# Sixteen-head attention: the outputs' turn and output product are issued behind the selectors, and the division behind the maximum

**Trace summary.** The page is one execution under the profiler, slowest core; times in us unless marked ns, Lnnn a source line. Parts: engine busy times, 40 slices in busy tenths (PEclk is TensorE's granted clock), DMA queues, the critical chain, the costliest instruction groups (busy, mean ns, idle before and its releaser), DMA issues. The chain is left out here.

```text
span 1965.0 us, 47525 instructions
## 1 busy us (share of the span) xinstructions
PE 1564.3 (80%) x17091; PEld 1013.5 (52%) x17098; DVE 1476.6 (75%) x3615; ACT 1191.9 (61%) x2318; POOL 148.8 (8%) x164
## 2 busy tenths in 40 slices
PE   6779999999999755078999899973199569999465
PEld 4546666666665532035666466653088436665233
DVE  6778777787787668877777689966299676666678
ACT  4565555555555538847777587752089556665376
POOL 0000000000000000000000000006656400000000
PEclk9879999999999868589999899985599889999755
DMA  7249600000000200000012000001122310000000
GB/s 281 50 99 200 95 0 0 0 0 0 0 0 0 76 6 1 0 7 17 13 30 71 1 3 3 2 2 44 60 65 78 106 44 12 7 12 2 1 12 32
DMA packets 74972, 70.26 MB, mean 36 GB/s; under 512 B 8672, under 2 KB 65890, under 8 KB 74411
## 3 DMA queue, kind: packets, MB, share of 16 engines
q1 hardware_dynamic: 70063, 57.47, 12.0%
q0 software_dynamic: 4544, 8.47, 1.3%
q10 hardware_dynamic: 192, 1.98, 0.2%
HBM read 40.16 MB, written 28.66 MB: 35 GB/s over the span
## 5 line engine op out<-in xcount | busy, mean ns | idle before, releaser
L917 PE MATMUL banks<-E_XT,arena 128*128 (+1 forms) x1536 | 374.5, 380 | 7.8 <-ACTq L837 7.8
L847 ACT ACTIVATE E_H<-E_h 128x512 f16<-128x512 f32 x256 | 161.3, 630 | 225.0 <-DVE E_h L875 225.0
L875 DVE SCALAR_TENSOR_TENSOR E_h<-banks,E_act_out 128x512 f32<-128x512 f32 x256 | 176.3, 689 | 108.5 <-ACT E_act_out L856 104.4
L937 PEld LDWEIGHTS banks<-arena,E_H 128*128 128x128 f16 x3072 | 186.7, 98 | 76.2 <-DVE E_H L881 30.8
L937 PE MATMUL banks<-arena,E_H 128*128 128x128 f16 x3072 | 213.4, 219 | 8.3 <-DVE E_H L881 8.3
L917 PEld LDWEIGHTS banks<-E_XT,arena 128*128 128x128 f16 x1536 | 140.0, 98 | 130.3 <-ACTq L837 7.9
L1978 DVE TENSOR_REDUCE X_neg_max<-banks 128x8 f32<-128x960 f32 x128 | 148.0, 1157 | 45.9 <-PE banks L2159 45.6
L881 DVE SCALAR_TENSOR_TENSOR E_H<-E_h,E_H 128x512 f16<-128x512 f32 x256 | 174.4, 681 | 0.0
L856 ACT ACTIVATE E_act_out<-banks 128x512 f32<-128x512 f32 x256 | 148.4, 580 | 0.0
L1885 ACT ACTIVATE X_PT<-banks 120x1024 f32<-120x1024 f32 x64 | 65.6, 1025 | 56.1 <-PE banks L2178 56.0
L1631 PE MATMUL banks<-wide,G_WT_down 128*128 128x512 f32 x48 | 23.6, 633 | 80.2 <-DVE wide L1586 80.2
(11 more groups left out here) (412 smaller groups left out, 3566.0 us busy)
## 6 DMA issues: line engine op xcount, KB each, us to landing
by_expert<-wide SPq DMA_DIRECT2D x1, 16770.0 KB, 95.5
E_xt<-by_expert SPq DMA_DIRECT2D x39, 130.0 KB, 2.2
wide<-results SPq DMA_DIRECT2D x8, 512.0 KB, 4.8
L_ctxT<-in_ctxT SPq DMA_DIRECT2D x16, 240.0 KB, 3.1
X_ctxT<-in_ctxT SPq DMA_DIRECT2D x16, 240.0 KB, 2.6
X<-in_x SPq DMA_DIRECT2D x4, 512.0 KB, 4.8
arena<-in_L_ffn_w_gate SPq DMA_DIRECT2D x8, 256.0 KB, 3.6
arena<-in_L_ffn_w_up SPq DMA_DIRECT2D x8, 256.0 KB, 4.0
```

The lines of the kernel that those rows point to most:

```text
L847: nc.scalar.activation(H[:, u % 2, 0, :], h[:, u % 2, :], ACT.Copy, scale=H_UP).then_inc(h_high.sem, 1)
L875: nc.vector.scalar_tensor_tensor(out=h[:, t % 2, :], in0=c.bank[2 + t % 2][:, :], scalar=1 / (X_UP * W_UP), in1=act_out[:, t % 2, :], op0= ...
L917: last = nc.tensor.matmul(bank[:, :], W[:, e, w_part, at:at + 128], XT[:, x_part, bass.ds(turn.i * TOK, TOK)], start=(k == 0), stop=(k == 2))
L937: last = nc.tensor.matmul(c.bank[6 + e % 2][:, b * D:(b + 1) * D], H[:, u % 2, h_part, b * S:(b + 1) * S], W[:, e % E, w_part, D_COLS + f ...
```

**Old kernel.**

| what | value |
| --- | --- |
| time, median of 3 (lowest to highest) | 1975.47 us (1970.56 to 1978.23) |
| profiled execution: its time, its span | 1966.78 us, 1965.0 us |
| TensorE matmul busy over the span | 1564.3 us (80%) |
| VectorE busy | 1476.6 us (75%) |
| ScalarE busy | 1191.9 us (61%) |
| maxima, X layers (L1978, 128 of them) | 148.0 us, 1157 ns each |
| exponentials, X layers (L1882 and L1885) | 71.4 + 65.6 us, 1115 and 1025 ns each |

**Reference program.**

```python
Q, K, V = proj(query, Wq, bq), proj(key_value, Wk, bk), proj(key_value, Wv, bv)
scores = jnp.einsum('bhqd,bhkd->bhqk', Q, K) / scale
attn = jax.nn.softmax(jnp.where(m, -1e9, scores), axis=-1)
ctx = jnp.einsum('bhqk,bhkd->bhqd', attn, V).transpose(0, 2, 1, 3).reshape(B, SQ, D_MODEL)
out = jnp.einsum('bsd,ed->bse', ctx, Wo) + bo
```

**Change tried.** In `many_heads`, nothing is added to or taken from the arithmetic; the order on three engines and one place in PSUM change.

- TensorE: the output product, the turn of the outputs (`O_TURNED`) and the turn of a finished batch (`OUT_TURNED`) go from the head of the step, ahead of the turned maxima and the scores, to behind the selectors. The turned maxima go behind the scores.
- The turned maxima (`NEG_TURNED`) go from the bank of the value product's output to the bank of the turned outputs (`TAIL`). So the output product and the turn now wait for ScalarE's copy of the turned maxima (`negT_made`), and the turned maxima wait until VectorE has read the outputs (`out_made`, `added`); the value product no longer waits for `negT_made`.
- ScalarE: the copy of a turned batch goes from the head of the step to behind the copy of the outputs.
- VectorE: the maximum and its two parts go ahead of the division and the addition of the result.

```diff
-        OUT_TURNED, NEG_TURNED = OT_BANK[:, 2 * S:3 * S], OT_BANK[:, 3 * S:4 * S]
+        OUT_TURNED, NEG_TURNED = OT_BANK[:, 2 * S:3 * S], TAIL[:, 3 * S:4 * S]
...
# ScalarE
-                    b, turned = slot.batch(t, 6), slot.runs(t - 1)
-                    if turned:
+                    if slot.runs(t - 1):
                         act.wait_ge(neg_turned.sem, slot.at(neg_turned, t - 1))
-                    if b is not None:
-                        act.wait_ge(out_turned.sem, slot.at(out_turned, b))
-                        act.wait_ge(o_done.sem, slot.at(o_done, b - 2))
-                        nc.scalar.activation(outT[:, b % 2, :], OUT_TURNED, ACT.Copy).then_inc(outT_made.sem, 1)
-                    if turned:
                         nc.scalar.activation(negT[:, (t - 1) % 2, :], NEG_TURNED, ACT.Copy).then_inc(negT_made.sem, 1)
...
                         nc.scalar.activation(OT[:, u % 2, :], OT_BANK[:, 0:2 * S], ACT.Copy).then_inc(oT_made.sem, 1)
+                    b = slot.batch(t, 6)
+                    if b is not None:
+                        act.wait_ge(out_turned.sem, slot.at(out_turned, b))
+                        act.wait_ge(o_done.sem, slot.at(o_done, b - 2))
+                        nc.scalar.activation(outT[:, b % 2, :], OUT_TURNED, ACT.Copy).then_inc(outT_made.sem, 1)
...
# VectorE: this block stood behind the division and the addition, and now stands ahead of them
+                    if slot.runs(t):
+                        dve.wait_ge(scored.sem, slot.at(scored, t))
...
+                        nc.vector.tensor_reduce(neg_max[:, :], by_head.rearrange("q i (g k) -> q i g k", g=GROUPS), AX.X,
+                                                ALU.max, negate=True).then_inc(maxed.sem, 1)
...
+                        nc.vector.tensor_copy(neg_parts[:, :, 0:HALF], four).then_inc(high_part.sem, 1)
...
+                        nc.vector.tensor_tensor(neg_parts[:, :, HALF:2 * HALF], four, neg_parts[:, :, 0:HALF], ALU.subtract
+                                                ).then_inc(low_part.sem, 1)
                     u = t - 4
                     if slot.runs(u):
...
# TensorE: behind the scores of t (the output product, the turns and the turned maxima stood ahead of them)
                         last.then_inc(scored.sem, 1)
+                    if slot.runs(t - 1):
+                        pe.wait_ge(low_part.sem, slot.at(low_part, t - 1))
+                        if slot.runs(t - 2):
+                            pe.wait_ge(negT_made.sem, slot.at(negT_made, t - 2))
+                        if slot.runs(t - 5):
+                            pe.wait_ge(out_made.sem, slot.at(out_made, t - 5))
+                        if slot.batch(t - 1, 7) is not None:
+                            pe.wait_ge(added.sem, slot.at(added, slot.batch(t - 1, 7)))
+                        nc.tensor.matmul(NEG_TURNED, neg_parts[:, :, :].rearrange("q f w -> q (f w)"), c.ident16[:, :],
+                                         start=True, stop=True, skip_group_check=True).then_inc(neg_turned.sem, 1)
...
                         last.then_inc(shifted_down.sem, 1)
+                    b = slot.batch(t, 7)
+                    if b is not None:
+                        pe.wait_ge(outT_made.sem, slot.at(outT_made, b))
+                        if slot.runs(t - 1):
+                            pe.wait_ge(negT_made.sem, slot.at(negT_made, t - 1))
...
+                        nc.tensor.matmul(RESULT, outT[:, b % 2, :], c.w(n + "_wo"), start=True, stop=False)
...
+                    u = t - 4
+                    if slot.runs(u):
+                        pe.wait_ge(oT_made.sem, slot.at(oT_made, u))
+                        if slot.runs(t - 1):
+                            pe.wait_ge(negT_made.sem, slot.at(negT_made, t - 1))
+                        pe.wait_ge(out_made.sem, slot.at(out_made, u - 1))
...
+                        for i in range(2):
+                            last = nc.tensor.transpose(O_TURNED[:, i * S:(i + 1) * S], OT[:, u % 2, i * S:(i + 1) * S], c.w("ident"))
+                        last.then_inc(o_turned.sem, 1)
+                    b = slot.batch(t, 6)
+                    if b is not None:
+                        pe.wait_ge(out_made.sem, slot.at(out_made, 2 * b + 1))
+                        nc.tensor.transpose(OUT_TURNED, out[:, b % 2, :, :].rearrange("q h d -> q (h d)"), c.w("ident")
+                                            ).then_inc(out_turned.sem, 1)
                     u = t - 3
                     if slot.runs(u):
...
                         pe.wait_ge(oT_made.sem, slot.at(oT_made, u - 1))
-                        if slot.runs(t - 1):
-                            pe.wait_ge(negT_made.sem, slot.at(negT_made, t - 1))
-                        elif slot.batch(t, 6) is not None:
-                            pe.wait_ge(outT_made.sem, slot.at(outT_made, slot.batch(t, 6)))
+                        if slot.batch(t - 1, 6) is not None:
+                            pe.wait_ge(outT_made.sem, slot.at(outT_made, slot.batch(t - 1, 6)))
```

More of the change, by code:

```diff
@@ L1955, in run @@
                         low_parts(slot, slot.trail(t - 1))
+                    if slot.runs(t):
+                        dve.wait_ge(scored.sem, slot.at(scored, t))
+                        by_head = S_BANKS.rearrange("q (i w) -> q i w", i=2)[:, :, 0:GROUPS * NK]
+                        if slot.s > 1 or t:
+                            dve.wait_ge(low_part.sem, slot.at(low_part, t - 1))
+                        nc.vector.tensor_reduce(neg_max[:, :], by_head.rearrange("q i (g k) -> q i g k", g=GROUPS), AX.X,
+                                                ALU.max, negate=True).then_inc(maxed.sem, 1)
+                        if slot.s == 1 and t == 0:
+                            dve.wait_ge(parts_clear, 1)
+                        four = neg_max[:, :].unsqueeze(1).broadcast_to([S, 4, HALF])
+                        dve.wait_ge(neg_turned.sem, slot.at(neg_turned, t - 1))
+                        dve.wait_ge(maxed.sem, slot.at(maxed, t))
+                        nc.vector.tensor_copy(neg_parts[:, :, 0:HALF], four).then_inc(high_part.sem, 1)
+                        dve.wait_ge(high_part.sem, slot.at(high_part, t))
+                        nc.vector.tensor_tensor(neg_parts[:, :, HALF:2 * HALF], four, neg_parts[:, :, 0:HALF], ALU.subtract
+                                                ).then_inc(low_part.sem, 1)
                     u = t - 4
@@ L1974, in run @@
                                                 ).then_inc(added.sem, 1)
[L1975 to L1988, removed]
                     if done is not None:
@@ L2092, in run @@
                 for t in range(slot.steps):
[L2093 to L2103, removed]
@@ L2162, in run @@
                         last.then_inc(scored.sem, 1)
+                    if slot.runs(t - 1):
[8 more added lines that the diff above has]
+                                         start=True, stop=True, skip_group_check=True).then_inc(neg_turned.sem, 1)
+                    u = t - 2
+                    if mask == "pairs" and slot.runs(u):
+                        pe.wait_ge(exped.sem, slot.at(exped, u - 1))
+                        at = (slot.turn * QUAD + u // 2) * NK
+                        for i in range(2):
+                            nc.tensor.matmul(ST_BANKS[0:NK, i * 512:(i + 1) * 512].rearrange("k (g q) -> k g q", g=GROUPS),
+                                             shut[:, at:at + NK], c.ident16[:, :].unsqueeze(1).broadcast_to([S, GROUPS, S]),
+                                             start=True, stop=False, skip_group_check=True)
                     u = t - 2
@@ L2181, in run @@
                         last.then_inc(shifted_down.sem, 1)
+                    b = slot.batch(t, 7)
[3 more added lines that the diff above has]
+                            pe.wait_ge(negT_made.sem, slot.at(negT_made, t - 1))
+                        if slot.runs(t - 5):
+                            pe.wait_ge(out_made.sem, slot.at(out_made, t - 5))
+                        pe.wait_ge(added.sem, slot.at(added, b - 1))
+                        nc.tensor.matmul(RESULT, outT[:, b % 2, :], c.w(n + "_wo"), start=True, stop=False)
+                        if slot.s == 1 and b == 0:
+                            pe.wait_ge(bo_made, 1)
+                        nc.tensor.matmul(RESULT, c.ones16[0:3, :], bo_parts[:, :], start=False, stop=True
+                                         ).then_inc(o_done.sem, 1)
+                    u = t - 4
[4 more added lines that the diff above has]
+                        pe.wait_ge(out_made.sem, slot.at(out_made, u - 1))
+                        if slot.batch(t - 1, 7) is not None:
+                            pe.wait_ge(added.sem, slot.at(added, slot.batch(t - 1, 7)))
+                        for i in range(2):
+                            last = nc.tensor.transpose(O_TURNED[:, i * S:(i + 1) * S], OT[:, u % 2, i * S:(i + 1) * S], c.w("ident"))
[5 more added lines that the diff above has]
```

(1 more changed line is left out.)

**Forecast.** TensorE was taken to bound the three sixteen-head layers, with VectorE nearly level in the middle one. Gains of about 15, 6 and 9 us gave 1975 - 30 = 1945 us, 1948 with some new waits; range 1922 to 1982 us.

**Effect.** The edit cost 2.8% of the run time.

The kernel became slower: 2028.83 us (2025.96 to 2030.62) against 1974.63 us for the kernel before, run beside it, a ratio of 1.0277 with a 95% interval of 1.0255 to 1.0298.

The account below looks back on a forecast made before the run.

Parts of the forecast that it names:

- Where the pace is set: In the three sixteen-head layers TensorE sets the pace, busy 152.83 of 160 us in the first; VectorE nearly level in the middle.
- The waits come back: Turns and output product behind the selectors, half a step later, cut waits for ScalarE's copy: about two fifths of 76 us.
- The 76: TensorE's waits for ScalarE's copy of the outputs: 39.8 + 16.8 us in two X layers, 19.6 us in the F layer.
- 15, 6 and 9: Expected gains in us from the first, middle and third sixteen-head layers.
- The rival that was priced: Turn and product stall in each of 192 steps, 0.3 us or more, on the turned maxima's copy: 1990 us; slower 0.18.
- the division out of the way of the maximum: On VectorE the division moves behind the maximum and no longer holds up the reduction while waiting for the turn; no size.

**Why the prediction was wrong.**

**Where the pace is set: right.** TensorE was named as the bound in these layers. With the change it is busy 160.00 of 160 us in the first, 166.26 of 170 in the middle and 170.00 of 170 in the third, and the others wait for it.

**The waits come back: right, but the size came near by luck.** About 30 us were expected, two fifths of some 76 us of TensorE's waits for ScalarE's copy of the outputs, by moving the turns behind the selectors. The 76 counts one wait twice: to the 39.8 and 19.6 us for which weight loads waited it adds the 16.8 us for which the products behind them waited, and in the trace those lie inside the waits of the weight loads. The products themselves waited for those 16.8 us in the first and third layers, and for 8.0 us in the middle one, which the sum left out:

```profile
PE banks L2113 <- ACT F_OT L1890: 8.0, 12, 0.9
```

With the change the copy's waits are gone from the list of waits. TensorE's time from the value product to what follows it fell by 20.7 us and that of the selectors by 5.4 us in the three layers, about 26 together; by layer that is 8, 11 and 7 us, where 15, 6 and 9 were expected. The 20.7 us come from 21 steps in which the turn followed the value product directly: there it started about 1.5 us after the value product's start, and what follows the value product now starts after 0.58 us.

**The step that failed: TensorE's own time was taken as unchanged.** The prediction counted what the moved products wait for, and not what they stand next to. The change put the turned maxima, in the third layer with the mask of the turned scores, between the scores and the turned scores. These are eight products each, on 32 rows apiece and on different rows, and as neighbours they overlap: both took 0.30 us of a step. Apart they took 0.59 us. Over 192 steps that is 109.8 us instead of 54.4. In the changed kernel, where TensorE has next to no gaps, this 55 us is the main cause of a loss of 54 us; the other gains and losses nearly cancel.

That it costs time by itself is shown in the third layer, at full granted clock in every kernel compared. With the turned maxima alone put between the two groups, and the rest of TensorE's order as in the kernel before, the layer took 256.0 us against 229.8, of it 17.5 us in the two groups; the whole change made it 250.5. With nothing moved, but both groups on the same rows, it took 238.9 us. That edit in the changed kernel cost nothing: 2030.15 us against 2028.83. Nor is it the later turned maxima: with these early again and only the mask between, the two groups of the third layer still took 36.5 us, against 36.3 with the change and 18.8 before.

The loss has two halves. Neighbours on the same rows take 0.44 us, so about 0.14 us of the 0.29 lost is the overlap of rows. The rest comes only with a product of full height between: in the timelines of the third layer the scores take 0.32 us when such a product follows and 0.22 us when other products of 32 rows follow. The Trainium skill, "TensorE: Matmul & The Clock Gate", Part 3 ("Packing small matmuls — row/col tiling"), says that small products on different row groups run at the same time; the timeline before, with its interleaved starts, agrees. The Trainium skill, "TensorEngine Tiling (Array Packing)", Key Properties, says "Mode switching requires drain"; the 0.32 against 0.22 us agrees with it, though no run shows the drain itself.

**A second cost that the prediction did not have.** The turns and the output product take 122.7 us instead of 100.7 in their new place between the 32-row selectors and the value product, which writes 32 columns at a time: the output product 0.42 us instead of 0.32 in one step, the turn 0.37 instead of 0.27. In the third layer they take about 33 us in every kernel that has them at the head of the step and 41 us in every kernel that has them behind the selectors. It fits the same reading, one more change of shape in each step, but no run moved these products alone, so that reading is argued from the traces and not shown. These 22 us and the 5 us of the mask eat up the 26 us that the waits gave back.

**The rival that was priced, stalls of turn and product on the copy of the turned maxima (1990 us), was not the reason.** TensorE has no gaps for it in the changed kernel. But another wait of the change stands behind the lost overlap: with the turned maxima and the mask ahead of the scores again and the rest of the change kept, the two groups fell to 55.6 us, and the kernel still took 2018.11 us; only 11 of the 54 us came back. The turned maxima then waited some 30 us, for their new bank, until VectorE had divided the outputs and added the result, which now come behind the maximum (the groups that end there 23.6 us longer), and the turns stayed dear (22.6 us). The prediction has the division out of the way of the maximum, and does not have it in the way of the turned maxima. So the change, in this arrangement, loses without its main cause too. The effects do not add: slow products on TensorE hide a wait that fast ones lay open.

**What to carry to other kernels.**

TensorE's busy time is no fixed sum over its products: before an order is changed, look in the timeline for starts that interleave, and price what loses its neighbour. Keep products of one tile shape on different rows next to each other, and count each change of shape in a step; here a full-height product between two 32-row groups cost about 0.29 us in each of 192 steps, more than the waits that the move removed. And a wait taken off the engine that sets the pace is worth only what the next dependence leaves of it.

**What was not expected of the hardware.**

The granted clock fell in kernels that gave TensorE no less to do. In the kernel before with the turned maxima alone between scores and turned scores, it was 0.77 in the first layer and 0.86 in the middle one, and with the two groups on the same rows 0.85 in the first, a mix of the two levels of 1.2 and 2.4 GHz; the kernel before had 0.98 there, and the changed kernel, with fewer gaps still, 0.99 and 0.97. TensorE was busy 201.97 of 210 us in the stretch at 0.77. Ahead of one fall in it, at full clock, TensorE was busy 26.06 of 27.30 us, the same share as the 152.83 of 160 us that the kernel before ran at 1.00. So the busy share does not tell these kernels apart, and the cause of the lower clock stays open. The first of these kernels took 69 us more than the change that it imitates; in the profiled executions 72 of 77 us lie in its two layers at the lower clock. So single moves are best compared in a layer where both kernels show a clock of 1.00.
